# Routing of two mixture-of-experts layers: ranks by matmul, one-hots in bf16, weights applied at the residual sum

## The chip, the cores and the metric

One core of a Trainium2 chip. The metric is the device time of one launch in microseconds (us), the median of several runs of a kernel, beside runs of the kernel that it is compared with. The kernel before: 936.86 us, the median of three runs (934.07 to 937.79).

## What is computed

Two transformer layers over 8 sequences of 256 tokens with 128 features; each layer is a cross attention followed by a feed-forward layer with eight experts, of which every token uses two. In the reference, shortened to what the change touches:

```python
x = x + L0_xattn(layernorm(x), ctx)
x = x + L0_ffn(layernorm(x))       # inner attention, then: t = rmsnorm(..)
#   probs = softmax(t @ router_w); vals, idx = top_k(probs, 2); w = vals / sum(vals)
#   y = sum over the two picks: w * ((silu(t @ w1[e]) * (t @ w3[e])) @ w2[e])
x = x + L1_xattn(layernorm(x), ctx)
x = x + L1_ffn(layernorm(x))
#   logits = x @ w_g; topv, topi = top_k(logits, 2); probs = softmax over the two
#   capacity = 640 tokens an expert, first choices counted ahead of second ones
#   rank = cumsum(one_hot(topi)) - 1; a token past the capacity drops that expert
#   out = sum over the kept picks: probs * (gelu(x @ c_fc[e]) @ c_proj[e])
```

## The kernel before, in words

The program is written for each engine by hand, with semaphores. The 2048 tokens lie as 16 tiles (`NT`) of 128 partitions. The stages follow one another: attention `a0`, inner attention `f0`, first expert layer, attention `a1`, second expert layer. What follows is of the two expert layers, `n` being 0 or 1.

*Normalisation and logits.* `experts_dve` normalises four groups of four tiles into `rows[0]` (L1096, L1099), TensorE transposes them and multiplies by the router's weights (`experts_pe`, L1651 and L1659), ScalarE copies the logits out (L824) and also copies the rows into `rows[1]` (L831). A row has 129 columns: 128 features and the token's weight for this choice. So there is one set of rows for each choice.

*Routing.* `gates` on VectorE is one chain: the helper `then` makes every instruction wait for the one ahead of it. For `n` = 0 it makes softmax (with one trip to ScalarE, L833), takes the two largest with `first_max` (L1187 to L1191, five instructions each), and writes the two weights into column 128. For `n` = 1 it takes the two largest logits, then makes the softmax of the two (L1296 to L1308). The picks, one-hot over experts, go to TensorE as `picks_b`, which counts with two matmuls (L1666, L1667): in `W[0]` how many of a tile's earlier tokens took the same expert, in `W[1]` each tile's totals. VectorE sums the totals over the tiles (`running_sums`, L1242 to L1247) and gets a token's rank. `sort_blocks` (`n` = 0) turns ranks into slots in an order by expert, each expert beginning at a new block of 128 tokens, and finds which expert each of the 40 blocks belongs to (L1277 to L1281). For `n` = 1 a slot is 640 times the expert plus the rank, and a pick past the capacity gets a slot out of range (L1316 to L1324).

*From slots to rows.* `find_rows` turns the list of slots round: for every block and place, which row stands there. One-hots of the place (`at_place`, L1226, four instructions of 8 tiles by 128) and of the block (`at_block`, L1222, 32 by 40) go to TensorE; GpSimd multiplies `at_block` with the tile's number and with the token's number in its tile (L613, L615), and 32 matmuls add up (L1673). Seven instructions more give `from_row` and `to_row` (L1230 to L1237). The semaphores on this way, in order: `picked`, `counted`, `located`, `at_places` and `numbered`, `found`, `placed`.

*Experts.* SP stores both sets of rows to HBM when the weights are in them (`store_rows`, L442). For `n` = 0, GpSimd gathers a block's rows with an indirect DMA (L627), the other engines take it through the expert, VectorE multiplies by the weight (L1130), GpSimd stores the result to `block_out` at the rows where it belongs (L634); 40 blocks in a ring of 8. For `n` = 1 each of eight experts has a queue of five tiles, gathered (L647), multiplied by the weights (L1167) and stored (L665) likewise. Each gather and store is one instruction of GpSimd for 128 rows. At the end of each layer SP fetches `block_out` back in four groups (L459) and VectorE adds the two choices to `X` (`add_back`, L1146).

Of the kernel before, what the change touches and what calls it, by code (L numbers as in the profile page):

```python
# [40 lines left out]
ROW = D + 1  # L41
# [180 lines left out]
def program(nc, x, ctx_in, w_square, biases, g1, g2, w_down, w_qk, w_v, w_up, router, w1, w2, w3,  # L222
            gate_w, c_fc, c_proj, consts, rope_tables, head_masks, token_rows, block_out, out):

    with ExitStack() as stack:  # L225
# [11 lines left out]

        rows = [sb(f"rows{k}", [P, NT, ROW]) for k in range(CHOICES)]
        U2 = rows[1][:, :, 0:D]
# [11 lines left out]
        for n in (NE, NE, NE, NT, NE * NE, BLOCKS, CHOICES * NT, 1, P):  # L251
            tables.append(const_f[:, at:at + n])
            at += n


        expert_left, expert_no, queue_at, tile_at, upto_e, block_no, tile_no, lane_no, place_no = tables
        upto_e = upto_e.rearrange("p (e f) -> p e f", e=NE)
# [8 lines left out]
        w_nat = rows[1][:, 0:8, 0:P]  # L266
# [59 lines left out]
        run_a = sb("run_a", [P, 2 * NT, NE])  # L326
        run_b = sb("run_b", [P, 2 * NT, NE])
# [3 lines left out]
        block_in = [T[:, n * ROW:(n + 1) * ROW] for T in pt for n in range(RING // 4)]  # L331
# [11 lines left out]
        block_i, place_i = [sb(f"{n}_i", [P, CHOICES * NT], I32) for n in ("block", "place")]  # L343
# [4 lines left out]
        at_block = whole(parts[0]).bitcast(F32)[:, 0:CHOICES * NT * BLOCKS].rearrange("p (t b) -> p t b", b=BLOCKS)  # L348
# [5 lines left out]
        kept = sb("kept", [P, 2 * NT])  # L354
# [3 lines left out]
        queue = [flat(w13_sb)[:, n * QT * ROW:(n + 1) * QT * ROW].rearrange("p (q c) -> p q c", c=ROW)  # L358
# [25 lines left out]
        for L in LAYERS:  # L384
# [16 lines left out]
            "t", "rms", "rr", "tT", "tT_sb", "lg", "lg_sb", "gate", "exp", "copied")} for n in range(2)]  # L401

        weighed, picked, counted, located, at_places, numbered, found, placed, merged, rows_out = [sem(n) for n in (
            "weighed", "picked", "counted", "located", "at_places", "numbered", "found", "placed", "merged", "rows_out")]
# [58 lines left out]
        def queues_sp(sp):  # L463
# [4 lines left out]
            sp.wait_ge(E["y"], NE * QT)  # L468
# [131 lines left out]
        def experts_pool(pool, n):  # L600
            s = M[n]
            for r in range(4):
# [12 lines left out]
            pool.tensor_tensor(number[:, :, BLOCKS:2 * BLOCKS], at_block, lane_no.unsqueeze(2).broadcast_to(shape), ALU.mult)\  # L615
                .then_inc(numbered, 1)

        def blocks_pool(pool):

            pool.wait_ge(rows_out, 16 * CHOICES)  # L620
# [19 lines left out]
        def queues_pool(pool):  # L640
            def fetch(e):
                if e >= len(queue):

                    pool.wait_ge(E["y"], QT * (e - len(queue) + 1))
# [7 lines left out]
            pool.wait_ge(rows_out, 2 * 16 * CHOICES)  # L652
# [162 lines left out]
        def route_act(act, n):  # L815
            s = M[n]
            for r in range(5):
# [252 lines left out]
        def experts_dve(dve, n):  # L1070
# [21 lines left out]
            def normalised(r):  # L1092
                dve.wait_ge(s["rr"], r + 1)
                for t in range(4 * r, 4 * r + 4):
                    if n == 0:
                        last = dve.scalar_tensor_tensor(rows[0][:, t, 0:D], U2[:, t, :], s2[:, t, :], g2_b[:],  # L1096
# [74 lines left out]
        def gates(dve, n):  # L1171
# [21 lines left out]
            if n == 0:  # L1193
# [674 lines left out]
```

## Time and profile before

| | us |
|---|---|
| median of three runs | 936.86 |
| the profiled execution | 933.66 |
| its span | 931.8 |

| engine | busy us | share of the span | instructions |
|---|---|---|---|
| TensorE, matmuls | 679.7 | 73% | 6284 |
| VectorE | 544.8 | 58% | 1384 |
| ScalarE | 380.8 | 41% | 664 |
| GpSimd | 310.7 | 33% | 407 |

In the rows below PE is TensorE, PEld its weight loads, DVE VectorE, ACT ScalarE, POOL GpSimd and SP SyncE. L12 is line 12 of the kernel before. The view by stage gives each engine's busy time in a stretch with the number of its instructions, and the granted clock of TensorE as a share of 2.4 GHz. In a timeline "x8" joins eight instructions that follow one another, and the bracket at the end is the engine's idle time ahead of them, with what ended it. Shares of the whole span say little here, as the stages have different limits; a stage is read by itself.

### The profile page before, as it was taken

What the parts mean: (1) busy time and instruction counts of PE and PEld (TensorE: products, weight loads), DVE (VectorE), ACT (ScalarE), POOL (GpSimd) and SP (SyncE); (2) the same over time, 40 slices, a digit from 0 to 9 for tenths busy, and PEclk for the clock granted to TensorE, in tenths of its full rate; (3) what the DMA queues carried; (4) which work ended last, traced back from release to release, by engine and by line L of the source; (5) the groups of instructions that cost most, each with busy time, mean ns of one, the idle gap of its engine ahead of it and who ended that gap; (6) DMA issues with size and microseconds to landing.
All of it is one profiled execution on the core that took longest, in us unless ns stands there. A gap on an engine that the chain in (4) does not pass through costs nothing. (4 is left out here: it accounts for less than half of the span.)

```text
span 931.8 us, 18212 instructions
## 1 busy us (share of the span) xinstructions
PE 679.7 (73%) x6284; PEld 482.7 (52%) x6285; DVE 544.8 (58%) x1384; ACT 380.8 (41%) x664; POOL 310.7 (33%) x407
## 2 busy tenths in 40 slices
PE   2699999947899999505778813789888854179980
PEld 2577877725677777403444402456555533057650
DVE  4877776526787775574333332888888746602222
ACT  2275556422655565302333302466566542033320
POOL 2323111013232210414777612233222010467772
PEclk9999999965999999655999965799999985579995
DMA  6800000000000000050111261000000001421115
GB/s 197 257 7 8 6 0 1 2 0 1 1 2 1 0 2 1 1 91 23 48 49 46 39 171 32 7 7 8 6 0 1 1 1 33 67 48 42 46 48 149
DMA packets 40338, 33.89 MB, mean 36 GB/s; under 512 B 4711, under 2 KB 34746, under 8 KB 40276
## 3 DMA queue, kind: packets, MB, share of 16 engines
q1 hardware_dynamic: 35156, 23.56, 10.0%
q0 software_dynamic: 5120, 9.50, 4.3%
q8 instruction: 40, 0.66, 0.3%
q14 instruction: 22, 0.18, 0.1%
HBM read 21.47 MB, written 12.62 MB: 37 GB/s over the span
## 5 line engine op out<-in xcount | busy, mean ns | idle before, releaser
L989 DVE TENSOR_REDUCE row_max<-W 128x4 f32<-128x512 f32 (+1 forms) x320 | 205.3, 684 | 72.9 <-PE W L1482 54.3
L767 ACT ACTIVATE PT<-ST 128x768 f32<-128x768 f32 (+1 forms) x192 | 161.8, 879 | 80.8 <-PE ST L1514 55.7
L1479 PE MATMUL W<-KS,QS 96*128 96x256 bf16 (+1 forms) x768 | 133.8, 268 | 25.7 <-DVE KS L981 8.1
L1479 PEld LDWEIGHTS W<-KS,QS 96*128 96x128 bf16 x768 | 72.2, 101 | 65.9 <-issue 15.7
L1510 PE MATMUL ST<-QS,KS 128*128 128x256 bf16 x384 | 100.4, 274 | 2.6 <-DVE QS L1008 2.1
L1533 PE MATMUL OT<-PT,VA 128*32 128x256 f32 (+1 forms) x1536 | 89.1, 350 | 1.0 <-ACT PT L767 1.0
L1482 PE MATMUL W<-const_b 128*128 128x128 bf16 x512 | 85.5, 228 | 0.0
L551 POOL TENSOR_TENSOR qk_s<-qk_s,qk_t 128x256 f32<-128x256 f32 (+1 forms) x16 | 15.9, 994 | 183.5 <-DVE qk_t L954 183.5
L1461 PE MATMUL W<-const_b,parts 128*96 128x128 bf16 x640 | 57.2, 236 | 13.1 <-POOL parts L571 9.0
L535 POOL TENSOR_TENSOR rstd<-var_eps,half_neg 128x2 f32<-128x2 f32 x24 | 16.9, 704 | 138.1 <-DVE var_eps L916 138.1
L757 ACT ACTIVATE KS<-W,hmask 96x1024 bf16<-96x1024 bf16 (+1 forms) x64 | 53.0, 891 | 19.7 <-PE W L1461 19.5
L1461 PEld LDWEIGHTS W<-const_b,parts 128*96 128x96 bf16 x640 | 46.4, 133 | 25.7 <-DVE row_max L989 11.7
L1533 PEld LDWEIGHTS OT<-PT,VA 128*32 128x32 f32 x1536 | 40.1, 109 | 32.3 <-issue 7.3
L1514 PE MATMUL ST<-const_b 128*128 128x128 bf16 x256 | 56.1, 219 | 0.0
L1513 PE MATMUL ST<-QS,KS 128*128 128x128 bf16 x256 | 56.0, 219 | 0.0
L1512 PE MATMUL ST<-const_b 128*128 128x128 bf16 x256 | 56.0, 219 | 0.0
L1482 PEld LDWEIGHTS W<-const_b 128*128 128x128 bf16 x512 | 52.4, 102 | 0.2
L706 ACT ACTIVATE xcT<-W 128x512 f32<-128x512 f32 (+1 forms) x24 | 12.6, 525 | 88.8 <-PE W L1394 62.8
L561 POOL TENSOR_TENSOR rest<-qk_s,parts 128x256 f32<-128x256 f32 (+1 forms) x48 | 28.7, 620 | 53.3 <-ACT parts L737 53.3
L627 POOL DMA_INDIRECT PT<-token_rows,in_from x40 | 39.0, 975 | 22.4 <-DVE out_to L1119 10.2
L634 POOL DMA_INDIRECT block_out<-PT,out_to x40 | 40.3, 1008 | 17.6 <-issue 10.9
L1705 PE MATMUL ST<-w_sb,TT 128*128 x80 | 45.3, 650 | 0.0
(247 smaller groups left out, 1402.1 us busy)
## 6 DMA issues: line engine op xcount, KB each, us to landing
token_rows<-rows SPq DMA_DIRECT2D x4, 1032.0 KB, 11.2
w_sb<-block_out SPq DMA_DIRECT2D x16, 256.0 KB, 4.5
ctx<-in_ctx SPq DMA_DIRECT2D x16, 128.0 KB, 2.2
w_sb<-in_L_ffn_w SPq DMA_DIRECT2D x2, 1024.0 KB, 7.3
cf_sb<-in_L_ffn_c_fc SPq DMA_DIRECT2D x1, 2048.0 KB, 15.6
block_out<-zero_row SPq DMA_DIRECT2D x1, 2048.0 KB, 9.1
out<-X SPq DMA_DIRECT2D x4, 256.0 KB, 2.8
const_f<-const_c SPq DMA_DIRECT2D x1, 672.5 KB, 7.3
```

Source lines behind the costliest of these rows:

```text
L757: last = act.activation(dst[:, 0:L.quad, j, :], bank, ACT.Copy, scale=hmask[0:MROW, col + j:col + j + 1])
L767: act.activation(PT[p % 4][:, :, 0:L.cols], ST[p % 2][:, :, 0:L.cols], ACT.Exp, scale=L.scale).then_inc(s["exp"], 1)
L989: dve.tensor_reduce(row_max[:, i, h:h + k], bank[:, 0:k * t].rearrange("p (h t) -> p h t", t=t), AX.X, ALU.max).then_inc(s["w_dve"], 1)
L1461: last = pe.transpose(bank[0:MROW, g * S + i * P:g * S + (i + 1) * P], parts[m.par][:, "QK".index(name), c:c + MROW], ident_b)
L1479: last = pe.matmul(bank[:, j * t:(j + 1) * t], QS[m.par][0:MROW, h // L.per_group, i * P:(i + 1) * P], KS[m.par][0:MROW, h, 0:t], start=Tr ...
L1482: last = pe.matmul(bank[:, j * t + i * P:j * t + (i + 1) * P], ident_b, masks[:, mask_of(L, i), :], start=False, stop=True)
L1510: last = pe.matmul(bank[:, 0:S], KS[b.par][:, h, 0:P], rhs, start=True, stop=not L.causal)
L1512: pe.matmul(bank[:, 0:P], ident_b, masks[:, 3 + mask_of(L, 0), :], start=False, stop=True)
L1513: pe.matmul(bank[:, S:S + P], KS[b.par][:, h, P:S], rhs[:, P:S], start=True, stop=False)
L1514: last = pe.matmul(bank[:, S:S + P], ident_b, masks[:, 3 + mask_of(L, 1), :], start=False, stop=True)
L1533: last = pe.matmul(OT[32 * g:32 * g + 32, (q // 2) * S + lo:(q // 2 + 1) * S], VA[b.par][:, j, h, :], PT[(h // 2) % 4][:, h % 2, src:src + ...
L1705: pe.matmul(ST[b.par][:, 0, :], block_xT[b.par], w13_sb[:, bass.ds(expert["up"], 1), :], start=True, stop=True)\
```

## The change

- The logits' two largest are picked for both layers in one way, without softmax. For `n` = 0 the weights come from the difference of the two logits: `exp` of it on ScalarE, then three small instructions (`share_of_sum`). For `n` = 1 the softmax of the two moves behind `find_rows` (`share_of_two`).
- TensorE makes the whole rank: to the count within a tile it adds, with one matmul for each earlier tile, that tile's picks, broadcast over all later tiles (17 matmuls for `n` = 0, 32 for `n` = 1). `running_sums` is gone, and the totals come out as a 17th column group.
- `at_block` becomes bf16, and compares with multiples of 128 (`block_at`), so that the shift is not needed. The four one-hot instructions over 1024 elements become 32 over 128, with a bf16 table `place_b` and the place as a scalar by pointer. One of the two multiplications goes from GpSimd to ScalarE. The block's experts and the weights of `n` = 0 are computed between the one-hots and the wait for `found`.
- Rows are the 128 features only, stored once, in four groups as they are normalised; a second choice reads the same row (`bitwise_and` with 2047). ScalarE's copy of the rows is gone, and `U2` has a tile of its own.
- Results are stored unweighted, and copied out of PSUM in one instruction for four tiles and one for the fifth (`n` = 1). The weights (`share`) are applied in `add_back`, with 4 instructions of 128 elements in place of one of 512.
- GpSimd's gathers of the second layer wait for `turned` in place of the weighted results. A table of constants has 96 columns more.

```diff
@@ store_rows
-            sp.wait_ge(weighed, n + 1)
-            sp.wait_ge(M[n]["t"], 4)
-            sp.wait_ge(M[n]["copied"], 4)
-            for k in range(CHOICES):
-                sp.dma_start(token_rows[n].rearrange("(k n p) c -> k p n c", k=CHOICES, p=P)[k], rows[k][:])\
-                    .then_inc(rows_out, 16)
+            for r in range(4):
+                sp.wait_ge(M[n]["t"], r + 1)
+                sp.dma_start(token_rows[n].rearrange("(n p) c -> p n c", p=P)[:, 4 * r:4 * r + 4, :],
+                             tokens[:, 4 * r:4 * r + 4, :]).then_inc(rows_out, 16)
@@ experts_pool
             pool.tensor_tensor(number[:, :, 0:BLOCKS], at_block, tile_no.unsqueeze(2).broadcast_to(shape), ALU.mult)\
                 .then_inc(numbered, 1)
-            pool.tensor_tensor(number[:, :, BLOCKS:2 * BLOCKS], at_block, lane_no.unsqueeze(2).broadcast_to(shape), ALU.mult)\
-                .then_inc(numbered, 1)
@@ queues_pool
-                    pool.wait_ge(E["y"], QT * (e - len(queue) + 1))
+                    pool.wait_ge(E["turned"], e - len(queue) + 1)
...
-                    pool.wait_ge(E["y"], n + 1)
+                    pool.wait_ge(E["y"], 2 * e + 1 + q // 4)
@@ route_act
-                if r < 4:
-                    if n == 0:
-
-                        act.wait_ge(merged, r + 1)
-                    act.activation(rows[1][:, tiles, 0:D], rows[0][:, tiles, 0:D], ACT.Copy).then_inc(s["copied"], 1)
-            act.wait_ge(s["gate"], 2 if n == 0 else 21)
-            act.activation(gb[:], ga[:], ACT.Exp).then_inc(s["exp"], 1)
+            def exps():
+                act.wait_ge(s["top"], 1)
...
+            if n == 0:
+                exps()
+            act.wait_ge(located, n + 1)
+            act.activation(number[:, :, BLOCKS:2 * BLOCKS], at_block, ACT.Copy, scale=lane_no).then_inc(numbered, 1)
+            if n == 1:
+                exps()
@@ blocks_dve
-            def weigh(b):
+            def result(b):
                 dve.wait_ge(F["down"], b.idx + 1)
-                dve.tensor_scalar(block_y[b.ring], (OT, W[2])[b.par][:, 0:P], block_in[b.ring][:, D:ROW], None, ALU.mult)\
-                    .then_inc(F["y"], 1)
+                dve.tensor_copy(block_y[b.ring], (OT, W[2])[b.par][:, 0:P]).then_inc(F["y"], 1)
@@ add_back
-                    dve.tensor_tensor(X[:, tiles, :], X[:, tiles, :], added[k][:, tiles, :], ALU.add).then_inc(F["sum"], 1)
+                    for t in range(4 * r, 4 * r + 4):
+                        last = dve.scalar_tensor_tensor(X[:, t, :], added[k][:, t, :], share[:, k * NT + t:k * NT + t + 1],
+                                                        X[:, t, :], ALU.mult, ALU.add)
+                    last.then_inc(F["sum"], 1)
@@ queues_dve
-                for q in range(QT):
-                    bank = W[q * P // 512][:, q * P % 512:q * P % 512 + P]
-                    dve.tensor_scalar(y_tok[e % 2][:, q, :], bank, place[:, q, D:ROW], None, ALU.mult)\
+                for bank, lo, n in ((W[0], 0, 4), (W[1], 4, 1)):
+                    dve.tensor_copy(y_tok[e % 2][:, lo:lo + n, :], bank[:, 0:n * P].rearrange("p (q c) -> p q c", c=P))\
                         .then_inc(E["y"], 1)
@@ gates
+            first_max(logit[:], s1, pick1)
+
+            then(dve.scalar_tensor_tensor(gb[:], pick1, -3e38, logit[:], ALU.mult, ALU.add))
+            first_max(gb[:], s2, pick2)
             if n == 0:
...
+                then(dve.tensor_tensor(picks_b[:, 0:NT, :], pick1, pick2, ALU.add))
+                dve.sem_inc(picked, 1)
+                then(dve.tensor_tensor(s3[:], s2[:], s1[:], ALU.subtract))
+                dve.sem_inc(s["top"], 1)
                 sort_blocks(dve, then)
             else:
-                first_max_logits(dve, n, then, first_max, wide)
+                then(dve.tensor_copy(picks_b[:], picks[:]))
+                dve.sem_inc(picked, 1)
+                queue_slots(dve, then)
             find_rows(dve, n, then)
+            if n == 1:
+                share_of_two(dve, then, wide)
@@ find_rows
-            then(dve.tensor_scalar(block_i[:], slot_i[:], P.bit_length() - 1, None, ALU.arith_shift_right))
...
-            then(dve.tensor_copy(block_f[:], block_i[:]))
+            then(dve.tensor_tensor(block_f[:], slot_f[:], place_f[:], ALU.subtract))
...
-                                   block_no.unsqueeze(1).broadcast_to(shape), ALU.is_equal))
+                                   block_at.unsqueeze(1).broadcast_to(shape), ALU.is_equal))
             dve.sem_inc(located, 1)
             for c, to in enumerate(at_place):
-                dve.tensor_tensor(to, place_f[:, 8 * c:8 * c + 8].unsqueeze(2).broadcast_to([P, 8, P]),
-                                  place_no.unsqueeze(1).broadcast_to([P, 8, P]), ALU.is_equal).then_inc(at_places, 1)
+                for t in range(8):
+                    last = dve.tensor_scalar(to[:, t, :], place_b[:], place_f[:, 8 * c + t:8 * c + t + 1], None, ALU.is_equal)
+                last.then_inc(at_places, 1)
+            if n == 0:
+                experts_of_blocks(dve, then)
+                share_of_sum(dve, then)
@@ sort_blocks
-            src = running_sums(dve, then, counts, NT)
-            then(dve.tensor_tensor(total[:], src[:, NT - 1, :], counts[:, NT - 1, :], ALU.add))
-            then(dve.tensor_tensor(rank[:, 0:NT, :], src[:, 0:NT, :], inside, ALU.add))
+            totals = W[0][:, NT * NE:(NT + 1) * NE]
...
+            both = lambda T: T.rearrange("p (k n) e -> p k (n e)", k=CHOICES)
+            then(dve.tensor_tensor(both(taken[:]), both(picks[:]),
+                                   bcast(rank[:, 0:NT, :].rearrange("p n e -> p (n e)"), 1, CHOICES), ALU.mult))
+            then(dve.tensor_reduce(slot_f[:], taken[:], AX.X, ALU.add))
@@ queue_slots
+            then(dve.scalar_tensor_tensor(taken[:], ranks(1), float(CAPACITY), picks[:], ALU.is_lt, ALU.mult))
+            then(dve.tensor_tensor(rank[:], ranks(1), queue_at.unsqueeze(1).broadcast_to([P, 2 * NT, NE]), ALU.add))
+            then(dve.tensor_tensor(rank[:], rank[:], taken[:], ALU.mult))
             then(dve.tensor_reduce(slot_f[:], rank[:], AX.X, ALU.add))
...
+            then(dve.tensor_scalar(slot_f[:], slot_f[:], float(NOWHERE), None, ALU.add))
@@ experts_pe
-            pe.matmul(W[0][:, 0:(n + 1) * NT * NE], before, flat, start=True, stop=True)
-            pe.matmul(W[1][:, 0:(n + 1) * NT * NE], ones_b[:], flat, start=True, stop=True).then_inc(counted, 1)
+            pe.matmul(W[0][:, 0:tiles * NE], before, picks_b[:, 0:tiles, :].rearrange("p n e -> p (n e)"),
+                      start=True, stop=False, skip_group_check=True)
+            for t in range(columns - 1):
+
+                later = columns - 1 - t
+                last = pe.matmul(W[0][:, (t + 1) * NE:columns * NE].rearrange("p (n e) -> p n e", e=NE), ones_b[:],
+                                 bcast(picks_b[:, t, :], 1, later), start=False, stop=t == columns - 2,
+                                 skip_group_check=True)
+            last.then_inc(counted, 1)
```

## Rows read from the trace of the kernel before

**Rows 1.** Busy time of each engine by stage, clock, DMA share

```profile
core 0: us, PE busy (x) PEld busy (x) DVE busy (x) ACT busy (x) POOL busy (x), PEclk, DMA share, GB/s
...
397.60:427.00 29.40, 3.23 (x34) 2.26 (x34) 25.12 (x67) 0.32 (x2) 5.60 (x2) 0.50 0.45 72
427.00:541.00 114.00, 86.21 (x360) 46.62 (x360) 38.84 (x159) 41.90 (x121) 79.32 (x80) 0.95 0.18 42
...
778.70:810.30 31.60, 3.44 (x34) 2.26 (x34) 27.06 (x66) 0.31 (x1) 5.60 (x2) 0.50 0.41 67
810.30:917.00 106.70, 85.45 (x336) 59.07 (x336) 18.19 (x56) 29.90 (x49) 77.77 (x80) 0.88 0.19 45
```

**Rows 2.** Timeline, VectorE, first routing; columns: start, length, engine, line, operation

```profile
397.64 0.29 DVE L1194 TENSOR_REDUCE gate_s<-logit 128x16 f32<-128x128 f32 x1 [4.93 <-ACT logit L824]
397.96 0.29 DVE L1195 TENSOR_TENSOR gate_a<-logit,gate_s 128x128 f32<-128x128 f32 x1
...
404.26 0.29 DVE L1254 TENSOR_TENSOR picks_b<-picks 128x128 bf16<-128x128 f32 x1
405.19 0.07 DVE L1242 MEMSET run_a<- 128x8 f32 x1 [0.64 <-PE W L1667]
...
410.72 0.42 DVE L1275 TENSOR_REDUCE slot_f<-picks 128x32 f32<-128x256 f32 x1
...
413.74 1.49 DVE L1222 TENSOR_TENSOR parts<-block_f,const_f 128x1280 f32<-128x1280 f32 x1
415.38 8.94 DVE L1226 TENSOR_TENSOR PT<-place_f,const_f 128x1024 bf16<-128x1024 f32 x4
...
426.81 0.15 DVE L1119 COPY in_from<-from_row 128x1 int32<-128x1 int32 x1
```

**Rows 3.** Timeline, TensorE, gate logits and row finding

```profile
388.79 1.72 PE L1659 MATMUL ST<-router_sb,tT 128*128 128x8 f32 x8
...
421.03 0.71 PE L1673 MATMUL W<-parts,PT 128*128 128x80 bf16 x8 [15.90 <-POOL parts L615]
```

**Rows 4.** The one-hots' line: lengths in ns, min/median/max

```profile
L1226 DVE TENSOR_TENSOR PT<-place_f,const_f x8: 1210/2273/3411, 415.4 to 805.9; 128x1024 bf16<-128x1024 f32 x8
```

**Rows 5.** Timeline, normalisation ahead of the first routing

```profile
386.70 1.12 DVE L1096 SCALAR_TENSOR_TENSOR rows<-rows,gate_s,g_b 128x128 f32<-128x128 f32 x4
```

**Rows 6.** Groups by line and shape: busy us, mean ns, idle before

```profile
L1099 DVE TENSOR_SCALAR rows<-X,tile_mv,gate_s 128x128 f32<-128x128 f32 x16 | 4.4, 342 | 0.1
...
L1345 DVE TENSOR_SCALAR TT<-TT,const_f 3x768 f32<-3x768 f32 x1 | 0.8, 849 | 0.0
```

**Rows 7.** Timeline, VectorE, second routing

```profile
778.69 0.29 DVE L1187 TENSOR_REDUCE gate_s<-logit 128x16 f32<-128x128 f32 x1 [5.90 <-ACT logit L824]
...
783.10 0.29 DVE L1293 CAST picks_b<-picks 128x256 bf16<-128x256 f32 x1
...
788.22 0.07 DVE L1242 MEMSET run_a<- 128x8 f32 x1 [0.18 <-DVE rows L1308]
...
796.52 1.49 DVE L1222 TENSOR_TENSOR parts<-block_f,const_f 128x1280 f32<-128x1280 f32 x1
```

**Rows 8.** Timeline, VectorE, residual sums of the first FFN

```profile
548.13 1.42 DVE L1146 TENSOR_TENSOR X<-X,w_sb 128x512 f32<-128x512 f32 x2 [1.46 <-DMA w_sb<-block_out]
...
551.52 1.42 DVE L1146 TENSOR_TENSOR X<-X,w_sb 128x512 f32<-128x512 f32 x2 [0.19 <-DMA w_sb<-block_out]
```

**Rows 9.** Timeline, GpSimd: first routing, gathers of both layers, first store of a queue

```profile
415.37 2.34 POOL L613 TENSOR_TENSOR parts<-parts,const_f 128x1280 bf16<-128x1280 f32 x1 [23.59 <-DVEq L1224]
...
505.66 0.97 POOL L627 DMA_INDIRECT PT<-token_rows,in_from  x1 [0.30 <-DVE PT L1130]
...
810.33 1.08 POOL L647 DMA_INDIRECT w_sb<-token_rows,from_row  x1 [6.58 <-DVEq L1238]
...
812.99 0.94 POOL L647 DMA_INDIRECT w_sb<-token_rows,from_row  x1 [0.30 <-issue]
...
839.10 1.02 POOL L665 DMA_INDIRECT block_out<-w_sb,to_row  x1 [3.96 <-DVE w_sb L1167]
```

More of the change, by code:

```diff
@@ L236, in program @@
         X = sb("X", [P, NT, D])
-        rows = [sb(f"rows{k}", [P, NT, ROW]) for k in range(CHOICES)]
-        U2 = rows[1][:, :, 0:D]
+        tokens = sb("tokens", [P, NT, D])
+        U2 = sb("U2", [P, NT, D])
         TT = sb("TT", [P, NT * P])
@@ L263, in program @@
         rope_t = sb("rope_t", [P, 48])
-        w_nat = rows[1][:, 0:8, 0:P]
+        w_nat = U2[:, 0:8, :]
         w_T = sb("w_T", [P, 8, P])
@@ L341, in program @@
         block_ei = sb("block_ei", [P, BLOCKS], I32)
-        block_i, place_i = [sb(f"{n}_i", [P, CHOICES * NT], I32) for n in ("block", "place")]
+        place_i = sb("place_i", [P, CHOICES * NT], I32)
         block_f, place_f = [sb(f"{n}_f", [P, CHOICES * NT]) for n in ("block", "place")]
@@ L400, in program @@
         M = [{k: sem(f"e{n}_{k}") for k in (
-            "t", "rms", "rr", "tT", "tT_sb", "lg", "lg_sb", "gate", "exp", "copied")} for n in range(2)]
-        weighed, picked, counted, located, at_places, numbered, found, placed, merged, rows_out = [sem(n) for n in (
-            "weighed", "picked", "counted", "located", "at_places", "numbered", "found", "placed", "merged", "rows_out")]
+            "t", "rms", "rr", "tT", "tT_sb", "lg", "lg_sb", "gate", "top", "exp")} for n in range(2)]
+        picked, counted, located, at_places, numbered, found, placed, merged, rows_out = [sem(n) for n in (
+            "picked", "counted", "located", "at_places", "numbered", "found", "placed", "merged", "rows_out")]
         F = {k: sem(f"block_{k}") for k in (
@@ L1139, in add_back @@
             for r in range(4):
-                tiles = slice(4 * r, 4 * r + 4)
                 back, before_it = back_in[r]
@@ L1150, in queues_dve @@
             for e in range(NE):
-                place = queue[e % len(queue)]
-                dve.wait_ge(queue_in[e % len(queue)], loads_before + 16 * QT * (e // len(queue) + 1))
                 dve.wait_ge(E["down"], 4 * e + 4)
@@ L1268, in sort_blocks @@
-            then(dve.tensor_reduce(ends[:], block_cmp[:, 0:NE, :], AX.X, ALU.add))
-            then(dve.tensor_tensor(starts[:], ends[:], n_blocks[:], ALU.subtract))
-            then(dve.tensor_scalar(starts[:], starts[:], float(P), None, ALU.mult))
-            then(dve.tensor_tensor(rank[:, 0:NT, :], rank[:, 0:NT, :],
-                                   starts[:].unsqueeze(1).broadcast_to([P, NT, NE]), ALU.add))
-            then(dve.tensor_tensor(picks[:, 0:NT, :], pick1, rank[:, 0:NT, :], ALU.mult))
@@ L1274, in sort_blocks @@
-            then(dve.tensor_tensor(picks[:, NT:2 * NT, :], pick2, rank[:, 0:NT, :], ALU.mult))
-            then(dve.tensor_reduce(slot_f[:], picks[:], AX.X, ALU.add))
+            each = n_blocks[:].unsqueeze(1).broadcast_to([P, NE, NE])
+            then(dve.tensor_tensor(block_cmp[:, 0:NE, :], each, under_e, ALU.mult))
+            then(dve.tensor_reduce(starts[:], block_cmp[:, 0:NE, :], AX.X, ALU.add))
+            then(dve.tensor_tensor(rank[:, 0:NT, :], ranks(0), starts[:].unsqueeze(1).broadcast_to([P, NT, NE]), ALU.add))
@@ L1331, in split_biases @@
         def split_biases(dve):
-            count = [5]
+            count = [6]
             def then(ins):
@@ L1650, in experts_pe @@
                     for i in range(4):
-                        last = pe.transpose(W[r % 2][:, i * P:(i + 1) * P], rows[0][:, 4 * r + i, 0:D], ident_f)
+                        last = pe.transpose(W[r % 2][:, i * P:(i + 1) * P], tokens[:, 4 * r + i, :], ident_f)
                     last.then_inc(s["tT"], 1)
@@ L1856 @@
     out = nc.dram_tensor("out_0", (B, S, D), F32, kind="ExternalOutput").ap()
-    token_rows = [nc.dram_tensor(f"token_rows{n}", (CHOICES * B * S, ROW), F32, kind="Internal").ap() for n in range(2)]
+    token_rows = [nc.dram_tensor(f"token_rows{n}", (B * S, D), F32, kind="Internal").ap() for n in range(2)]
     block_out = nc.dram_tensor("block_out", (CHOICES * B * S, D), F32, kind="Internal").ap()
```

127 lines of the change are left out of this document (48 added, 79 removed).

## The prediction

> **What bounds the kernel now.** I read the view by stage first [rows 1]. Between the attention layers stand two routings, 397.6 to 427 us and 778.7 to 810.3 us, and in both VectorE is busy for 25 to 27 us while TensorE does 3 us: nothing else runs, and nothing of the work behind them can start. They are VectorE's chain, one small instruction after another, each waited for before the next. The block stage between 427 and 541 us is of another kind: GpSimd issues one indirect DMA about every 1.3 us (0.97 us and a gap of 0.30 [rows 9]), two for each of 40 blocks, and 40 of 2.6 us are 104 of its 114 us. The queue stage behind the second routing holds the same 80 DMAs in its 106.7 us [rows 1]. So what ends a routing earlier starts GpSimd's row of DMAs earlier and should reach the end undiminished, and what makes the experts' own arithmetic cheaper gives nothing.
>
> Next I read the timeline of VectorE through a routing. The first: gates from 397.64, picks written at 404.26, TensorE's counts there at 405.19, the comparison with the block numbers (`at_block`) done at about 415.3, four one-hots in 8.94 us, `from_row` in use at 426.81 [rows 2]. The second: 778.69, 783.10, 788.22, 798.05 (796.52 and 1.53) [rows 7] and, on GpSimd, 810.33 [rows 9]. An instruction of 128 elements takes 0.29 us and starts some 0.325 us after the one ahead of it; one of 256 takes 0.42, so 1.02 ns an element [rows 2].
>
> **The change part by part, first routing.** *To the picks.* Softmax, its trip to ScalarE and four weight instructions go: 11 instructions of 0.325 stand ahead of the write of the picks, 3.6 us in place of 6.6 (404.26 less 397.64). Gain 3.0.
>
> *The count.* Two matmuls become 17, of which 16 shrink from 128 to 8 columns, 1088 columns in all. From the picks' write to the first use of the counts it took 0.93 us [rows 2]. The clock stands at 0.50 here [rows 1], its lower level of 1.2 GHz, and matmuls of 80 columns follow one another there in 0.067 us (eight in 0.71 with one drain [rows 3]), which is their columns at 1.2 GHz. So 0.9 us by columns, 1.2 us if nothing under 80 columns is faster than those: with write, start and drain 1.95, a loss of 1.0. No row has such small bf16 matmuls. The bound above is the float32 gate matmul of 8 columns, eight in 1.72 [rows 3], so 0.213 each: 16 of them are 3.4, 2.2 more.
>
> *From the counts to `located`.* It took 10.1 us. The running sum's nine instructions go, the experts of the blocks move behind the one-hots, both picks are multiplied in one instruction. Seven instructions remain (0.33, 0.32, 0.26, 0.25, 0.33, 0.46, 0.45), four of 0.22 and `at_block` with 1.53: 4.8 us. Gain 5.3.
>
> *The one-hots.* Four instructions of 1024 elements become 32 of 128 with a pointer scalar, all bf16. The four took 1.21 us at best and 3.4 at worst [rows 4]: the slow ones stand beside GpSimd's two multiplications, the first of 2.34 from 415.37 [rows 9], so VectorE waited for GpSimd. One of the two goes to ScalarE, which has until the one-hots' end and so some 5 us for it. The price of the 32: four pointer instructions of 128 elements took 1.12 together and one such takes 0.34 [rows 5, 6], a pace of 0.26. A tensor_scalar with one pointer over 768 elements took 0.85 [rows 6], less than the 0.96 that a two-input one would (half of 1.42, and 256 times 1.02 ns [rows 8]), so such an instruction passes more than one element a cycle; at four, 96 elements fewer make it 0.16. I take 0.16: 5.1 us, and 2.3 us of waiting for GpSimd, as above, with a start 7.5. Ends: 5.1 with no waiting, 10.5 with 0.26 and the waiting.
>
> The Trainium skill, VectorE: DVE Perf Modes, section on the TRN2 errata, speaks against this cut: an instruction pays a fixed latency however little it does, and it advises tiles of at least 512 elements. By its 58 cycles and a quarter of 128 the 32 would take 3.0 us (an estimate of that page), and the sum would be 4 us better, about where rival (a) ends; I take the rows' pace.
>
> *Behind the one-hots.* Five instructions for the blocks' experts (0.26, 0.25, 0.53, 0.52, 0.22) and three for the shares (0.7) now stand between the last one-hot and the wait for `found`: 2.5 us. TensorE's last eight matmuls, 0.71, lie under them. Then 1.6 as before, seven instructions. `located` to use: 11.7 in place of 11.5; loss 0.1 to 0.2. The first routing gains 3.0 - 1.0 + 5.3 - 0.1 = 7.2.
>
> **Second routing.** Eleven instructions to the picks in place of fourteen: 3.6 for 4.4, gain 0.8. The count is 32 matmuls, 256 columns and then 248 down to 8, 3968: 3.3 to 3.6 us at 1.2 GHz, 4.5 with write and drain. It took 5.1 from picks to use, since the softmax of the weights lay between; that moves behind the routing. Gain 0.6. The bound above, 31 at 0.213, costs 3.1. Counts to `located`: 4.4 for 9.8, gain 5.4. The one-hots as above, no experts of blocks; TensorE's last group is 0.8: 9.9 for 11.4, gain 1.5. In all 8.3.
>
> **What is paid.** *Residual sums.* Eight sums of 512 elements (0.69 each, 1.42 for a pair [rows 8]) become 32 of 128 with a pointer, at 0.26; a group of four with its wait takes 1.17, a pair of groups 2.33. Before, VectorE waited for the DMA ahead of each pair (1.46 us ahead of 548.13; the last pair began at 551.52 and took 1.42 [rows 8]); now the pairs from the second on follow their own pace, and 548.13 with three of 2.33 ends at 555.1 for 552.9. I take 2.2 for the second stage too, both on the path: 4.35.
> *Results of a queue.* The first of a queue's two copies holds four tiles, 384 elements more, so the first store starts 0.35 later; GpSimd waits there for the first queue (839.10, 3.96 idle [rows 9]) and for the last: 0.7.
> *The weights of the second routing.* Thirteen instructions, 4.5 us, run while GpSimd issues the first gathers, where VectorE was idle. A gather takes 0.94 us beside an idle VectorE and 0.97 beside a working one [rows 9]: 0.3 with its gap for the first ones. VectorE is next wanted for the first queue's results, over 20 us later (the store at 839.10 follows them), so the work itself is hidden.
> *Constants.* 96 columns more in the first load: 0.2. The cast of `place_no` hides behind the weights' load. The row stores start during the normalisation, at half the bytes and a whole routing ahead of the gathers that wait for them; they were not the last thing before either. ScalarE's copies of the rows lay beside TensorE's transposes: nothing.
> Paid in all 5.55; the net gain is 7.2 + 8.3 - 5.55 = 9.95 us.
>
> **Rivals.** (a) The one-hots neither wait nor cost over 0.16: 4.8 us better, net 14.75. For it: one of two GpSimd multiplications is gone. Against: the slow pair in [rows 4].
> (b) They cost 0.26 and wait: 6 worse, net 3.95.
> (c) The count's small matmuls cost 0.213 each: 5.3 worse, net 4.65. Against: [rows 3] has 0.067 for bf16.
> (d) The moved softmax keeps GpSimd from making its gathers: the two overlap for 3.6 us, so up to 3.3 worse, net 6.65. A rule of the Trainium skill is of this kind: SBUF — State Buffer, the trap "DVE blocks DMA", has GpSimd unable to write descriptors while VectorE holds the shared port pair. By the gathers' rows [rows 9] it costs 0.03 us a gather.
> (e) Slower: every small instruction with a pointer costs its whole 0.34 us [rows 6] and not the pace. The 64 one-hots then cost 11.4 more and the residual sums 4.2 more: net loss 5.65. It turns when such an instruction costs 0.09 us over what I took. Against: four in 1.12.
> That the change doesn't do what it says is excluded for the running sums, since the instructions are gone; for the one-hots it is (b).
>
> **How the numbers follow.** The profiled execution took 933.66 us, its span 931.8, under the median of 936.86 and under all three runs (934.07 to 937.79). By its own time the sum is 923.7, by the median 926.9; I take the middle of the bases, 935.3, and so 925.3. Chances: forecast 0.50 (922 to 929), (a) 0.20 at 920.5, (b) 0.10 at 931.3, (c) 0.08 at 930.6, (d) 0.07 at 928.6, (e) 0.05 at 940.9. The range from 917.5 to 932.5 takes in (a) with the runs' scatter of 2 us, (b), (c) and (d). Half a per cent, 4.7 us, is about what a measurement of this kernel can tell from no change: faster has the forecast, (a), (d) and half of (c), 0.81; the same (b) and the other half, 0.14; slower (e), 0.05.
>
> **What would show it.** From the first gate instruction to `located` some 10.4 us and 12.6 in the second; 32 one-hots in 7.5; the last use of the `found` sum without a wait in the first routing; GpSimd's first gather 7 and 8 us sooner after the logits; both stages of DMAs as long as before; each residual stage 2 us longer. It is wrong if `located` comes early and the one-hots take over 10 us, if TensorE's count takes over 6 us in the second routing, or if the stages behind stretch.

## The result, and the profile after

The changed kernel takes 922.51 us (median of four runs, 921.59 to 923.24) against 936.79 for the kernel before: a ratio of 0.985, 95% interval 0.983 to 0.987. The forecast was 925.3 with a range from 917.5 to 932.5. The profiled execution took 922.18 us, its span 920.4.

The view by stage of the changed kernel, columns as in [rows 1]; cut at the first gate instruction, the first gather, the last store of a layer and the last residual sum:

```profile
core 0: us, PE busy (x) PEld busy (x) DVE busy (x) ACT busy (x) POOL busy (x), PEclk, DMA share, GB/s
...
401.23:424.04 22.81, 4.02 (x49) 3.25 (x49) 19.58 (x82) 1.58 (x2) 2.34 (x2) 0.50 0.00 1
424.04:535.03 110.99, 85.55 (x360) 45.94 (x360) 36.18 (x150) 42.02 (x121) 78.30 (x80) 0.96 0.17 43
535.03:550.68 15.65, 0.00 (x0) 0.00 (x0) 8.94 (x32) 0.00 (x0) 0.98 (x1) 0.50 0.66 178
...
775.23:798.22 22.99, 6.54 (x64) 5.45 (x64) 16.98 (x64) 1.36 (x1) 2.35 (x2) 0.57 0.00 1
798.22:902.45 104.23, 83.32 (x336) 57.58 (x336) 17.21 (x43) 30.21 (x50) 76.83 (x80) 0.89 0.17 45
902.45:920.40 17.95, 0.00 (x0) 0.00 (x0) 8.94 (x32) 0.00 (x0) 0.97 (x1) 0.50 0.66 180
```

The same stages, cut alike in each trace, with a second profile of the change (e9, below). The layer `a1` is cut here at TensorE's first matmul on its context, for a reason that the residual sums will show:

| stage, us | before | change | change, second profile |
|---|---|---|---|
| start to the first gate instruction | 397.64 | 401.23 | 400.09 |
| first routing, to the first gather | 30.31 | 22.81 | 22.83 |
| blocks, to the last store | 111.33 | 110.99 | 111.07 |
| last store to the first matmul on the context | 21.81 | 21.88 | 22.14 |
| rest of `a1`, to the second routing | 217.59 | 218.32 | 217.73 |
| second routing | 31.64 | 22.99 | 22.99 |
| queues, to the last store | 105.10 | 104.23 | 104.02 |
| residual sums and output | 16.34 | 17.93 | 18.22 |

Outside the attention layers (first and fifth line) the change gains 7.50 + 0.34 - 0.07 + 8.65 + 0.87 - 1.59 = 15.7 us; by the second profile 15.3. The fronts differ by 3.6 and 2.5 us the other way, so that the spans of the first two columns are only 11.4 apart; the medians are 14.3 apart.

VectorE's timeline through the first routing, which answers to [rows 2]:

```profile
401.23 0.28 DVE L1184 TENSOR_REDUCE gate_s<-logit 128x16 f32<-128x128 f32 x1 [4.84 <-ACT logit L818]
...
404.78 0.29 DVE L1195 TENSOR_TENSOR picks_b<-picks 128x128 bf16<-128x128 f32 x1
...
406.51 0.29 DVE L1244 TENSOR_TENSOR tile_cmp<-W,const_f 128x128 f32<-128x128 f32 x1 [1.11 <-PE W L1647]
...
409.78 1.49 DVE L1215 TENSOR_TENSOR parts<-block_f,const_f 128x1280 bf16<-128x1280 f32 x1
411.42 7.41 DVE L1220 TENSOR_SCALAR PT<-place_b,place_f 128x128 bf16<-128x128 bf16 x32
418.75 0.21 DVE L1258 TENSOR_TENSOR block_cmp<-expert_blocks,const_f 128x64 f32<-128x64 f32 x1
...
421.22 0.20 DVE L1227 TENSOR_SCALAR row_no<-W 128x40 f32<-128x40 f32 x1
...
422.90 0.15 DVE L1120 COPY in_from<-from_row 128x1 int32<-128x1 int32 x1
```

Gates to picks 3.55 us, picks to counts 1.73, counts to `located` (411.27) 4.76, one-hots 7.41 and no wait ahead of 421.22. Through the second, which answers to [rows 7]:

```profile
775.22 0.29 DVE L1184 TENSOR_REDUCE gate_s<-logit 128x16 f32<-128x128 f32 x1 [5.90 <-ACT logit L818]
...
778.78 0.30 DVE L1201 CAST picks_b<-picks 128x256 bf16<-128x256 f32 x1
783.02 0.42 DVE L1294 SCALAR_TENSOR_TENSOR taken<-W,picks 128x256 f32<-128x256 f32 x1 [3.94 <-PE W L1647]
...
785.94 1.49 DVE L1215 TENSOR_TENSOR parts<-block_f,const_f 128x1280 bf16<-128x1280 f32 x1
787.58 7.41 DVE L1220 TENSOR_SCALAR PT<-place_b,place_f 128x128 bf16<-128x128 bf16 x32
795.80 0.20 DVE L1227 TENSOR_SCALAR row_no<-W 128x40 f32<-128x40 f32 x1 [0.81 <-PE W L1656]
```

TensorE's ranks in both routings, to set against [rows 3]: 0.07 us a matmul in the first, 0.11 in the second.

```profile
405.34 1.14 PE L1647 MATMUL W<-picks_b,ones_b 128*128 128x128 bf16 x16
...
779.45 3.53 PE L1647 MATMUL W<-picks_b,ones_b 128*128 128x248 bf16 x31
```

GpSimd's timeline, to set against [rows 9]: its one multiplication begins with the one-hots, the gathers follow sooner, and the first store of a queue is waited for 3.64 us.

```profile
411.41 2.34 POOL L609 TENSOR_TENSOR parts<-parts,const_f 128x1280 bf16<-128x1280 bf16 x1 [15.96 <-DVEq L1217]
424.04 1.22 POOL L621 DMA_INDIRECT PT<-token_rows,in_from  x1 [10.29 <-DVE out_to L1120]
...
798.21 1.11 POOL L641 DMA_INDIRECT w_sb<-token_rows,from_row  x1 [8.31 <-DVEq L1235]
799.62 0.96 POOL L641 DMA_INDIRECT w_sb<-token_rows,from_row  x1 [0.30 <-issue]
800.89 0.94 POOL L641 DMA_INDIRECT w_sb<-token_rows,from_row  x1 [0.30 <-issue]
...
826.69 1.02 POOL L659 DMA_INDIRECT block_out<-w_sb,to_row  x1 [3.64 <-DVE w_sb L1164]
```

The residual sums behind the blocks and at the end, to set against [rows 8]: from the second pair on they run without a wait, 24 in 6.76 us.

```profile
541.27 2.31 DVE L1146 SCALAR_TENSOR_TENSOR X<-w_sb,share,X 128x128 f32<-128x128 f32 x8 [7.35 <-DMA w_sb<-block_out]
543.91 6.76 DVE L1146 SCALAR_TENSOR_TENSOR X<-w_sb,share,X 128x128 f32<-128x128 f32 x24 [0.32 <-DMA w_sb<-block_out]
...
910.87 6.76 DVE L1146 SCALAR_TENSOR_TENSOR X<-w_sb,share,X 128x128 f32<-128x128 f32 x24 [0.23 <-DMA w_sb<-block_out]
```

### The profile page after: what moved, and what is told of

Its sections match the earlier page's. It is cut to its first block, busy times and chain, and to the rows that moved or that the text cites. A ratio compares the mean times of both kernels' runs of the same rounds, so it can differ in the third digit from the quotient of the medians.

```text
span 920.4 us, 18337 instructions
## 1 busy us (share of the span) xinstructions
PE 684.3 (74%) x6329; PEld 488.0 (53%) x6330; DVE 532.4 (58%) x1425; ACT 379.4 (41%) x658; POOL 304.5 (33%) x405
## 4 chain that ended last, share of the span: by engine, by line
PE 53%; DVE 20%; issue 10%; DMA 7%; POOL 4%; ACT 4%; SPq 1%; DVEq 0%; POOLq 0%; ACTq 0%
PE OT L1508 7%; DVE row_max L990 7%; PE W L1454 6%; PE ST L1485 4%; PE W L1436 4%; PE ST L1732 3%; PE W L1457 2%; PE W L1402 2%; PE ST L1688 2%; PE OT L1743 2%; PE W L1743 2%; PE ST L1489 1%; DMA PT<-token_rows,in_from 1%; PE ST L1488 1%; PE ST L1487 1%
## 5 line engine op out<-in xcount | busy, mean ns | idle before, releaser
L1454 PEld LDWEIGHTS W<-KS,QS 96*128 96x128 bf16 x768 | 72.9, 102 | 64.9 <-issue 15.7
L1365 PE MATMUL W<-const_f,xn 128*128 128x128 f32 x48 | 12.1, 340 | 45.2 <-DVE xn L928 30.0
```

The source lines that it names most:

```text
L1454: last = pe.matmul(bank[:, j * t:(j + 1) * t], QS[m.par][0:MROW, h // L.per_group, i * P:(i + 1) * P], KS[m.par][0:MROW, h, 0:t], start=Tr ...
```

## The experiments

Each ran beside new runs of the kernel before; the ratio to these, with its interval, stands with each median. The change itself, run once more (e9), has 921.78 and 0.9835 (0.9815 to 0.9856). Kernels cannot be told apart within some 2 us by time, so the stages decide where they can. The edits are cut to their main lines.

**The front: 3.6 us later.**

```diff
+ for t in tables + [np.zeros(96)]], 1)       # e1: before, 96 columns more
- sp.dma_start(const_f[:], consts)            # e2: the change, in two loads
+ sp.dma_start(const_f[:, 0:cut], consts[:, 0:cut])
  ...
+ sp.dma_start(const_f[:, cut:], consts[:, cut:])
```

> The kernel before with 96 unused columns more in its constants, as the change has them; nothing else. Theory (the larger first load holds the front back): the constants land at about 10.3 us in place of 9.0, the first gate instruction at 398.5 to 401.2 in place of 397.6, and the time is 0.9 to 3.6 us over before, 937.7 to 940.4. Rival (the front's 3.6 us come from elsewhere, the new place of U2 and of the weights or the cast of place_no): they land within 0.3 us of 9.0, the gates start within 0.3 of 397.6, and the time is 936.8.

> The change with its constants in two loads: the identity, masks and selectors first, the routing's tables behind all other early loads; place_no is cast on GpSimd ahead of the normalisation instead of on VectorE at the start. Theory (the larger first load holds the front back): the first part lands before 9.0 us, the gates start at 396.5 to 398.5 in place of 401.2, and the time is 918.5 to 920 in place of 922.5. Rival (it is elsewhere): the gates still start at 400 to 401.5, and the time is within 0.7 of 922.5.

> The change once more, with nothing edited, for a second profile of it. Theory (the routings and the DMA stages are fixed by the code, the attention layers' lengths scatter from one execution to the next): both routings come out at 22.8 and 23.0 us within 0.1, the first gate instruction between 399.5 and 401.5, the attention layer between the routings 0.5 to 2.5 us off its 224.55, and the time is 922.5. Rival (a kernel has its own length of the attention layers): front and layer come out within 0.2 us of 401.23 and 224.55.

e1: the first cast of the constants begins at 10.12 us in place of 9.01 and the gates at 400.18, but the time is 936.04 beside 937.69, ratio 0.998 (0.9967 to 0.9994). e2: the cast begins at 8.57, the gates still at 400.31, and the time is 922.72, 0.984 (0.9821 to 0.9859). The theory of the load falls: it moves the start by a microsecond and nothing of that arrives in the time. In e9 both routings come out within 0.02 us of the first profile and the front 1.1 us off. In all the profiles of this study the gates begin between 397.64 and 401.23, with the kernel before lowest in one execution and at 400.18 in e1, which differs from it by unused columns. The change's own front, which e3 to e7, e9 and e11 leave as it is, spreads from 398.94 to 401.23. So most of the 3.6 us can be scatter of single executions; what sets it was not tried.

**The one-hots.**

```diff
- for t in range(8):                          # e3: as before the change
-     last = dve.tensor_scalar(to[:, t, :], place_b[:], place_f[:, ...], None, ALU.is_equal)
+ dve.tensor_tensor(to, place_f[...], place_no[...], ALU.is_equal)
- pool.tensor_tensor(number[:, :, 0:BLOCKS], at_block, tile_no[...], ALU.mult)
+ dve.tensor_tensor(number[:, :, 0:BLOCKS], at_block, tile_no[...], ALU.mult)   # e4
```

> The change with the four one-hots of 1024 elements in float32 of the kernel before, in place of 32 of 128. Theory (the 32 small ones are the gain): they take 8.9 us in place of 7.4 in each routing, and the time is 925.5. Rival (the gain is that only one of two GpSimd multiplications is left beside them): four at 1.21 us behind a wait of 2.3 us take 7.1 to 7.4, and the time is 922.0 to 922.5.

> The change with the multiplication by the tile's number taken from GpSimd and made by VectorE ahead of the one-hots. Theory (the first one-hot waits for GpSimd's 2.34 us): the multiplication takes 1.3 us (1280 elements at 1.02 ns), the 32 one-hots 5.2 us in place of 7.4, each routing is 0.9 us shorter, and the time is 920.7. Rival (the first one-hot waits for something else, such as its own operands): the one-hots still take 7.4 us, each routing is 1.3 longer, and the time is 925.1.

VectorE in e3:

```profile
410.14 6.81 DVE L1219 TENSOR_TENSOR PT<-place_f,const_f 128x1024 bf16<-128x1024 f32 x4
416.88 0.21 DVE L1257 TENSOR_TENSOR block_cmp<-expert_blocks,const_f 128x64 f32<-128x64 f32 x1
```

VectorE in e4:

```profile
410.13 1.49 DVE L1214 TENSOR_TENSOR parts<-parts,const_f 128x1280 bf16<-128x1280 bf16 x1
411.54 5.29 DVE L1218 TENSOR_SCALAR PT<-place_b,place_f 128x128 bf16<-128x128 bf16 x32
416.74 0.22 DVE L1256 TENSOR_TENSOR block_cmp<-expert_blocks,const_f 128x64 f32<-128x64 f32 x1
```

e3: the old one-hots take 6.81 us in the changed kernel, less than the 32 small ones with their 7.41, and each routing is 0.6 shorter (22.23 and 22.39). The time is 920.58, 0.9826 (0.9807 to 0.9846). The rival held and more: what shortened the one-hots from 8.94 us [rows 2] is that one of GpSimd's two multiplications went to ScalarE; cutting them into 32 costs 0.6 us. e4: with no GpSimd beside them the 32 take 5.29, a pace of (5.29 - 0.25) / 31 = 0.163 us, and with the multiplication ahead of them 6.7 in place of 7.4; the routings are 22.10 and 22.27, each 0.7 shorter where 0.9 was expected, as the multiplication took 1.49 us for 1.3. The wait was for GpSimd, as the theory has it: in the change the longest of the one-hots takes 2.37 us and the median 0.24, in e4 all take 0.25. The time, 921.97 and 0.983 (0.9815 to 0.9845), is too near to tell.

**The ranks and the softmax.**

```diff
- pe.matmul(W[0][:, (t + 1) * NE:...], ones_b[:], bcast(picks_b[:, t, :], 1, later), ...)   # e6
+ src = running_sums(dve, then, counts, NT)
- find_rows(dve, n, then)                     # e7
- share_of_two(dve, then, wide)
+ share_of_two(dve, then, wide); queue_slots(dve, then); find_rows(dve, n, then)
```

> The change with the ranks of both routings by VectorE's running sums again and TensorE's two matmuls of before; everything else as the change has it. Theory (the ranks on TensorE bring only what their matmuls leave of it): the running sums cost 2.98 us in the first and 4.17 in the second routing by the rows of before, the count shrinks by 0.8 and 3.3, so the routings are 2.2 and 0.9 us longer, and the time is 925.6. Rival (the ranks on TensorE are the bulk of what the two routings gained between counts and placed slots): 5.3 and 5.4 us come back, less 0.8 and 3.3, so 6.6 in all, and the time is 929.

> The change with the softmax of the second routing's weights ahead of the ranks again, beside TensorE's count, as before. Theory (the move behind the routing costs the gathers nothing): the second routing is 0.9 us longer, since the softmax takes 5.1 us from the picks and the count 4.24; the first three gathers still take 0.94 to 1.11 us and the queues' stage 104.2 to 104.8, and the time is 923.4. Rival (the moved softmax holds the gathers back): the first gathers are shorter and the stage of queues loses over 0.5 us, so that the time is 922.5 or less.

e6: the routings take 25.01 and 24.08 us, 2.2 and 1.1 more than the change's: the theory's 2.2 and 0.9, not the rival's 6.6. The time is 927.64, 0.9889 (0.9861 to 0.9916), some 2 us more than that; its last stage is 1.1 longer, the rest is open. So the ranks by TensorE carry a fifth of the 16.2 us that the routings gained. By the timelines the larger part of the rest is small instructions that fell out of the chain; that was not undone by itself. e7: the second routing takes 23.72, 0.7 more (forecast 0.9). The first gathers take 1.08, 0.96 and 0.94 us and the queues 103.93, as with the softmax beside them, so its move cost the gathers nothing. Its time, 921.86 and 0.983 (0.9806 to 0.9854), cannot show 0.7.

**The residual sums and what stands behind them.**

```diff
- dve.scalar_tensor_tensor(X[:, t, :], added[k][:, t, :], share[...], X[:, t, :], ALU.mult, ALU.add)
+ dve.tensor_tensor(X[:, tiles, :], X[:, tiles, :], added[k][:, tiles, :], ALU.add)         # e5
  add_back(dve, 0)
+ for k in range(11):                                                                       # e11
+     dve.tensor_tensor(run_in[:], const_f[:, 0:2 * P], const_f[:, 0:2 * P], ALU.add)
```

> The change with its residual sums as plain sums of 512 elements, as before; the weights of the two experts are left out of them. Theory (the 32 weighted sums of 128 elements stand on the path in both stages, 2.0 us in the first and 1.6 in the last by the profile): the block stage's end falls back to 13.7 us from the last store to the last sum in place of 15.2 to 15.9, the kernel's end to 16.3 in place of 18, and the time is 918.9. Rival (the DMAs that bring the rows back set both stages anyway): both stages stay within 0.5 us, and the time is 922 to 922.5.

> The change with a wait of 5.0 us put ahead of the attention layer behind the blocks: eleven additions of 256 elements, one after the other on VectorE (0.46 each by the rows of 0.42), that nothing uses. Theory (the layer begins at the lower granted clock and gets the higher one 44.6 to 51.8 us later, at about the same instant of the kernel however early the layer begins; each us of that costs 0.55 us of the layer's length): the layer itself takes 222 to 224 us, so that about half of the 5 us is given back, and the time is 925. Rival (the layer takes its time from wherever it begins): nothing is given back, and the time is 927.5.

e5, which leaves out the weights of the two experts: the sums end 13.55 us after the last store in place of 15.65 (13.65 in the kernel before), and the last stage takes 16.69 in place of 17.93. Yet the time is 921.45, 0.9819 (0.9795 to 0.9843), where 918.9 was expected. TensorE's timeline shows where the first 2 us went. In the kernel before:

```profile
561.09 0.69 PE L1394 MATMUL W<-const_f,ctx 128*128 128x128 f32 x2 [4.85 <-DMA ctx<-in_ctx]
```

In the change:

```profile
556.91 0.69 PE L1369 MATMUL W<-const_f,ctx 128*128 128x128 f32 x2 [2.94 <-DMA ctx<-in_ctx]
```

In e5:

```profile
555.64 0.69 PE L1367 MATMUL W<-const_f,ctx 128*128 128x128 f32 x2 [4.86 <-DMA ctx<-in_ctx]
```

TensorE stands and waits for the context of `a1`, and the longer VectorE sums, the less it waits: 21.8, 21.9 and 21.7 us after the last store in the three. SP's queue in the change says why: the clearing of `block_out` for the next layer goes out ahead of the context.

```profile
537.20 5.67 SPq L456 DMA_DIRECT2D w_sb<-block_out  x8
547.37 0.36 SPq L452 DMA_DIRECT2D block_out<-zero_row  x1
547.86 6.55 SPq L433 DMA_DIRECT2D ctx<-in_ctx  x2
```

The list of DMA issues gives that clearing 2048 KB and 9.1 us to landing:

```profile
block_out<-zero_row SPq DMA_DIRECT2D x1, 2048.0 KB, 9.1
```

The first context load behind it takes 9.0 us to land, where the median of all sixteen context loads is 2.1, and TensorE's matmul begins 9.5 us after the clearing goes out in the kernel before, in the change and in e5 alike. No run leaves the clearing out; e12, below, sends the loads ahead of it.

e11 agrees in its trace: with 5.07 us put ahead of the layer the wait for the context is gone, and the matmul comes 24.1 us after the last store, 2.2 later and not 5.

```profile
556.36 0.69 PE L1370 MATMUL W<-const_f,xn 128*128 128x128 f32 x2 [25.04 <-DVE xn L930]
556.84 0.63 PE L1374 MATMUL W<-const_f,ctx 128*128 128x128 f32 x2
```

The layer, counted from its first VectorE instruction, is shorter, as expected, but 2.9 of the 5.07 us lay in this wait. From the context on it takes 218.8 us for 218.3, so the clock gave nothing back. The time does not settle it: 926.45, 0.9874 (0.9848 to 0.99), 4.7 over e9, with executions from 922.2 to 927.3 and the profiled one at 922.8.

A part by the clock remains. The granted clock stands at 0.50 (1.2 GHz) while the sums run and comes back to 1.00 (2.4 GHz) early in the layer: in the change near the start of the stretch below, in e5 near its end. The change, then e5:

```profile
595.00:600.00 5.00, 4.07 (x30) 2.50 (x28) 4.14 (x11) 4.56 (x5) 1.26 (x1) 0.94 0.06 17
```

```profile
595.00:600.00 5.00, 4.95 (x24) 3.44 (x23) 2.74 (x8) 4.87 (x6) 1.26 (x1) 0.57 0.00 0
```

In e5 it comes later although TensorE began 1.3 us earlier, and the layer from the context on takes 220.3 us in place of 218.3. That is no mark of e5. In eight of the fourteen profiles this layer has a mean granted clock of 0.87 or 0.88 and takes 217.6 to 219.1 us; in the other six it has 0.85 or 0.86 and takes 220.0 to 221.0, and among these are e2, e4 and e7, whose residual sums are the change's. So a layer that this change does not touch moves the time by as much as some of its parts do.

**A version that beats both.**

```diff
+ dve.tensor_tensor(number[:, :, 0:BLOCKS], at_block, tile_no[...], ALU.mult)   # e8: as e4, and one-hots as e3
+ act.activation(added[1][:, t, :], added[1][:, t, :], ACT.Copy, scale=share[...])
+ if b.known and b.idx == 2: experts_of_blocks(dve, later[0])
- place_f = sb("place_f", ..., F32)                                             # e10: e8 with bf16 operands
+ place_f = sb("place_f", ..., BF16)
  store_rows(sp, 0)                                                             # e12: e8, context early
+ for par in range(2): first_context(sp, a1, par)
```

> The change improved by what the profile shows: the tile's multiplication on VectorE, four one-hots of 1024 in place of 32 of 128, the blocks' experts computed behind the issue of the first three gathers and the shares behind the blocks, and the second of each pair of weighted sums as one plain sum of 512 elements, with ScalarE weighing its rows as they come. Theory: the one-hots with the multiplication take 6.0 us in place of 7.4, the first routing is 3.1 us shorter (its last matmuls are then waited for), the second 1.4, both residual stages 1.5 shorter, and the time is 915. Rival (the experts' values reach TensorE too late for the first blocks, and ScalarE is slower than the pair it relieves): the block stage is 2 us longer and the residual stages are unchanged, and the time is 919.5 to 920.

> The combined kernel with all operands of the wide comparisons and of the tile's multiplication in bf16: place_f, block_f and the three tables. Theory (these instructions go by elements whatever the type): at_block and the multiplication still take 1.49 us and the four one-hots 1.22, the routings 20.2 and 21.6 us, and the time is 917.8. Rival (all operands of two bytes pass faster, at up to two elements a cycle): the six instructions lose 0.5 us each, the routings are 3 us shorter, and the time is 913 to 914.

> The combined kernel (float32 comparisons) with the two loads of the context for the second attention layer issued by SyncE ahead of the blocks, in place of behind the clearing of block_out. Theory (behind the blocks it is not VectorE's sums that end last but the context, queued behind the clearing's 2048 KB): TensorE's wait for the context, 4.03 us in the combined kernel, is gone; from the last store of a block to the first matmul on the context 17.9 us in place of 22.1; the layer behind it loses at most 0.45 of each us gained to the clock, and the time is 913.6 to 915.5. Rival (the layer's end is set by its clock alone, whenever it begins): the wait goes, the layer from that matmul on is 4 us longer, and the time is 917.8.

e8: 917.78, 0.9778 (0.9756 to 0.98), where 915 was expected. The routings take 20.22 and 21.60 us (2.6 and 1.4 less; 3.1 and 1.4 expected), the last stage 17.20 (0.7 less; 1.5 expected), and 22.1 us still lie between the last store and the context. e10: 916.43, 0.9772 (0.9753 to 0.9792), and its instructions are as long as e8's with float32, 1.49 and 4.62 us:

```profile
408.82 1.49 DVE L1237 TENSOR_TENSOR parts<-block_f,block_b 128x1280 bf16<-128x1280 bf16 x1
...
411.87 4.62 DVE L1243 TENSOR_TENSOR PT<-place_f,place_b 128x1024 bf16<-128x1024 bf16 x4
```

Its first routing, 19.85 us, is 0.37 shorter than e8's, but by a wait behind these instructions (0.50 us ahead of L1129 in e8). The Trainium skill, VectorE: DVE Perf Modes, section What auto-detection actually checks, has a `tensor_tensor` pass two elements a cycle only where every tensor is 16-bit with a step of one. Here `place_f` stands still along the row, so the unchanged 1.22 us of a one-hot agree with it.

e12: 913.33, 0.9738 (0.9713 to 0.9763). The wait is gone:

```profile
548.09 0.69 PE L1380 MATMUL W<-const_f,xn 128*128 128x128 f32 x2 [18.24 <-DVE xn L933]
548.57 0.63 PE L1384 MATMUL W<-const_f,ctx 128*128 128x128 f32 x2
```

That is 17.4 us after the last store in place of 22.1 (17.9 expected), and the rest of the layer takes 221.0 in place of 220.4: the theory held, with the time 0.3 us under its 913.6 to 915.5.

## Why the prediction was right, and where it was not

The sign and the routings were right: 7.5 us for a forecast of 7.2, and 8.65 for 8.3. Term by term, with the forecast in brackets, first routing: to the picks 3.07 (3.0), count -0.8 (-1.0), counts to `located` 5.3 (5.3), located to use -0.05 (-0.1). The second: 0.85 (0.8), 0.9 (0.6), 5.4 (5.4), 1.5 (1.5).

"The net gain is ... 9.95 us" was 5.3 to 5.8 us short of the profiles' 15.3 to 15.7 outside the attention layers. The routings are 0.65 of this; these steps made the rest:

- *"Both on the path", the residual sums.* The size was nearly right (2.0 and 1.6 us, for 2.2 each), the place of the first was not. The chain was followed on VectorE alone; who waits behind it was not asked. The wait of 4.85 us on TensorE was in the trace of before. e5, e11 and e12 show the first 2.0 as hidden: of the 4.35 us 1.7 were paid (2.2 by the second profile).
- *"0.7" for the results of a queue and "0.3" for the gathers.* The first pair of copies does hold the first store up: the two take 0.89 us, and the store begins 1.49 after they do, for 1.16 before. But TensorE's results were there sooner, 27.0 us after the first gather in place of 27.6 (the granted clock was back at 1.00 after 15.8 us in place of 17.1), and GpSimd's wait is 3.64 us for 3.96 [rows 9]. At the last queue the store came with nothing but its usual 0.30 ahead, for 0.90 before. The stage is 0.9 to 1.1 us shorter where 1.0 was to be paid: 1.9 of the difference. What part of the change, if any, shortened it was not tried.
- *The blocks* gained 0.3 and the *constants'* 0.2 cannot be found (e1, e2).
- *The cause of the one-hots' gain.* "At four, 96 elements fewer make it 0.16" and the 2.3 us of waiting were exact, and so was their sum. But the prediction did not ask what the four old one-hots would take with one GpSimd multiplication gone. e3 shows it as less, so the cut into 32 is a loss: [rows 4] already had the old form at 1.21, so 4.84 for four, under the 5.1 for 32.
- *The base.* "The middle of the bases, 935.3" mixed a low execution with the median. Only stages that repeat (routings within 0.02 us) should be taken from one profile; the attention layers scatter by 3.

So 925.3 was 2.8 us too high: the base lay 1.5 under the median of before, the net 4.3 under the 14.3 between the medians. That the two partly cancelled was luck.

The rivals. By the time alone (a) could not be told from the forecast, as 922.5 lies between its 920.5 and 925.3; the traces decide. (a) fell: the one-hots wait 2.3 us for GpSimd. (b) and (e) fell: the pace is 0.163 us. (c) fell: 31 matmuls take 3.53. (d) fell by e7 and the gathers' 0.94 to 0.96.

On the pages named ahead of the result: by VectorE: DVE Perf Modes, section on the TRN2 errata, of the Trainium skill, the 32 one-hots were estimated at 3.0 us; measured without GpSimd they take 5.29, and the measurement decides. Its advice, tiles of at least 512 elements, agrees with e3. SBUF — State Buffer of the Trainium skill, section Who interferes with whom, has a VectorE instruction in a two-port mode and one of GpSimd block one another for a whole instruction; the one-hot of 2.37 us beside GpSimd's 2.34 agrees. The page's trap "DVE blocks DMA", which is of such two-port instructions, shows in no gather here (0.94 to 0.96 us after the first, with or without the softmax); the softmax beside the gathers is mostly instructions of two inputs and reductions, so this was hardly a trial of it.

## What to carry to other kernels

Follow a step that gets longer to whoever waits behind it: if that engine also waits for a DMA, as TensorE here for the context, only what exceeds that wait is paid. Undo one part at a time, since a change can hold a part that loses (the 32 one-hots) under one that gains (one GpSimd multiplication less beside them). Take from a single profile only the stages that repeat, and look at what a queue sends ahead of a load that is needed next.

## What the runs showed of the hardware that was not expected

An instruction of 128 bf16 elements with a pointer scalar runs at 0.163 us, so eight in a row take 1.30 us; one of 1024 with two inputs takes 1.22, with float32 and with bf16 operands alike. Behind a clearing of 2048 KB, one instruction of 0.36 us on SP, the 128 KB next on the same queue took 9.0 us to land, and TensorE waited 2.8 to 4.9 us for them in twelve of the fourteen profiles. And the attention layer's length goes with its granted clock: 217.6 to 219.1 us at a mean of 0.87 or 0.88, 220.0 to 221.0 at 0.85 or 0.86; why the clock comes back later in some executions was not tried.
